# Nine instead of eight of 17 chunks by seven block products, with S1 = A21 + A22 summed by an accumulating DMA

## What was changed

FAST has nine pairs instead of eight, in each of passes 1 to 3. The signs of the form change: S1 is now A21 + A22. It isn't made by VectorE: where A21 was loaded, GpSimd issues a second transfer that adds A22 from memory (128x512, 256 KB) onto it, 27 in all. S1 so belongs to the group of raw blocks, which now has four blocks, and the group of sums has three (S2, S3, S4), made by two operations of VectorE. The product with S1 moves to the first group. Raw blocks of a fast chunk are read only once the sum has landed. GpSimd's transfers of the output are issued at two fixed chunks of the next pass, between the new ones. The buffer res moves to a place that the first pass uses for other data.

```diff
@@ -21,14 +21,18 @@
 
 G11, G21, G12, G22 = range(4)
 
-S1, S3, S2, S4 = range(4)
+S1 = A21
+S2, S3, S4 = range(3)
 T1, T3, T2, T4 = range(4)
 
 BA, BE, BF, BG, C11, C12, C21, C22 = range(8)
 
 
 
-FAST = (1, 3, 5, 7, 8, 10, 12, 13)
+FAST = (1, 2, 4, 6, 7, 9, 10, 12, 13)
+
+
+ADD_AT, FILL_AT = 3, 7
 
 
 def pass_of(c):
...
@@ -171,6 +177,9 @@
 
         def raw_in(eng, c):
             eng.wait_ge(raw_loaded[place(c)], 16 * sum(place(d) == place(c) for d in range(c + 1)))
+
+        def s1_in(eng, c):
+            eng.wait_ge(s1_loaded[place(c)], 16 * sum(place(d) == place(c) and fast(d) for d in range(c + 1)))
 
         def last_fast(p):
             return max(c for c in range(p * STEPS, (p + 1) * STEPS) if fast(c))
...
@@ -261,9 +270,9 @@
                 if n >= 3:
                     pool.wait_ge(t4L_ready, n - 2)
                 nc.gpsimd.tensor_tensor(Tf[:, T1], b12, b11, ALU.subtract).then_inc(tpart, 1)
-                nc.gpsimd.tensor_tensor(Tf[:, T3], b22, b12, ALU.add).then_inc(tpart, 1)
+                nc.gpsimd.tensor_tensor(Tf[:, T3], b22, b12, ALU.subtract).then_inc(tpart, 1)
                 pool.wait_ge(tpart, 3 * n + 1)
-                nc.gpsimd.tensor_tensor(Tf[:, T2], b22, Tf[:, T1], ALU.add).then_inc(tpart, 1)
+                nc.gpsimd.tensor_tensor(Tf[:, T2], b22, Tf[:, T1], ALU.subtract).then_inc(tpart, 1)
                 pool.wait_ge(tpart, 3 * n + 3)
                 nc.gpsimd.tensor_tensor(T4f[:, n % 3], b21, Tf[:, T2], ALU.subtract).then_inc(tf_ready, 1)
 
...
@@ -279,15 +288,22 @@
                 if s == PAIRS // 2:
                     pool.dma_start(out[0], xt[0]).then_inc(out_filled, 16)
 
-            for p in range(PASSES - 1):
-                pool.wait_ge(out_filled, 16 * (p + 1))
-                pool.wait_ge(complete, 4 * (p + 1))
-                pool.dma_start(out[p], res[:], accum_op=ALU.add).then_inc(out_stored, 16)
-                pool.wait_ge(out_stored, 16 * (p + 1))
-                if p + 1 < PASSES - 1:
-                    pool.dma_start(out[p + 1], xt[p + 1]).then_inc(out_filled, 16)
-                else:
-                    pool.dma_start(res[:], xt[p + 1]).then_inc(res_loaded, 16)
+            for c in range(STEPS, CHUNKS):
+                p = pass_of(c)
+                if fast(c):
+                    raw_in(pool, c)
+                    pool.dma_start(raw_of(c)[:, S1], adj[p, pair_of(c), :, A22], accum_op=ALU.add)\
+                        .then_inc(s1_loaded[place(c)], 16)
+                if c % STEPS == ADD_AT:
+                    pool.wait_ge(out_filled, 16 * p)
+                    pool.wait_ge(complete, 4 * p)
+                    pool.dma_start(out[p - 1], res[:], accum_op=ALU.add).then_inc(out_stored, 16)
+                if c % STEPS == FILL_AT:
+                    pool.wait_ge(out_stored, 16 * p)
+                    if p < PASSES - 1:
+                        pool.dma_start(out[p], xt[p]).then_inc(out_filled, 16)
+                    else:
+                        pool.dma_start(res[:], xt[p]).then_inc(res_loaded, 16)
 
         @block.scalar
         def _(act):
...
@@ -302,14 +318,15 @@
 
             def a_high(c):
                 g = first_group(c)
-                blocks = 3 if fast(c) else 4
                 raw_in(act, c)
+                if fast(c):
+                    s1_in(act, c)
                 slot_free(g)
-                nc.scalar.activation(high_of(g)[:, 0:blocks], raw_of(c)[:, 0:blocks], ACT.Copy).then_inc(aH_ready, 2)
+                nc.scalar.activation(high_of(g)[:, :], raw_of(c)[:, :], ACT.Copy).then_inc(aH_ready, 2)
                 if fast(c):
                     act.wait_ge(s_ready, sum(fast(d) for d in range(c)) + 1)
                     slot_free(g + 1)
-                    nc.scalar.activation(high_of(g + 1)[:, :], S[:], ACT.Copy).then_inc(aH_ready, 2)
+                    nc.scalar.activation(high_of(g + 1)[:, 0:3], S[:, 0:3], ACT.Copy).then_inc(aH_ready, 2)
 
             def xg_high(half):
                 b = slice(2 * half, 2 * half + 2)
...
@@ -355,6 +372,10 @@
             def finish_first():
 
                 act.wait_ge(bias_loaded, 16)
+
+                act.wait_ge(vL_ready, PAIRS)
+                act.wait_ge(tL_ready, len(FAST))
+                act.wait_ge(t4L_ready, len(FAST))
                 for j in range(4):
                     act.wait_ge(summed, 4 * first_group(STEPS - 1) + j + 1)
                     nc.scalar.activation(res[:, j], acc[:, j], ACT.Identity, bias=bias_s[:, j % 2:j % 2 + 1])\
...
@@ -405,28 +426,26 @@
                 n = sum(fast(d) for d in range(c))
                 r = raw_of(c)
                 raw_in(dve, c)
+                s1_in(dve, c)
                 if n:
                     dve.wait_ge(aL_ready, 2 * first_group(max(d for d in range(c) if fast(d))) + 4)
                 if pass_of(c) >= 2:
                     dve.wait_ge(complete, 4 * pass_of(c))
-                nc.vector.tensor_tensor(S[:, S1:S3 + 1], r[:, A21:A21 + 1].to_broadcast([P, 2, G]), r[:, A22:A11 + 1],
-                                        ALU.subtract).then_inc(spart, 1)
-                dve.wait_ge(spart, 2 * n + 1)
-                nc.vector.tensor_tensor(S[:, S2], r[:, A11], S[:, S1], ALU.subtract).then_inc(spart, 1)
-                dve.wait_ge(spart, 2 * n + 2)
-                nc.vector.tensor_tensor(S[:, S4], r[:, A12], S[:, S2], ALU.subtract).then_inc(s_ready, 1)
+                nc.vector.tensor_tensor(S[:, S2], r[:, S1], r[:, A11], ALU.subtract).then_inc(s2_ready, 1)
+                dve.wait_ge(s2_ready, n + 1)
+                nc.vector.tensor_tensor(S[:, S3:S4 + 1], r[:, A22:A12 + 1:A12 - A22],
+                                        S[:, S2:S2 + 1].to_broadcast([P, 2, G]), ALU.subtract).then_inc(s_ready, 1)
 
             def a_low(c):
                 g = first_group(c)
-                blocks = 3 if fast(c) else 4
                 dve.wait_ge(aH_ready, 2 * g + 2)
-                nc.vector.tensor_tensor(low_of(g)[:, 0:blocks], raw_of(c)[:, 0:blocks],
-                                        high_of(g)[:, 0:blocks].bitcast(f32), ALU.subtract).then_inc(aL_ready, 2)
+                nc.vector.tensor_tensor(low_of(g)[:, :], raw_of(c)[:, :], high_of(g)[:, :].bitcast(f32), ALU.subtract)\
+                    .then_inc(aL_ready, 2)
 
             def s_low(c):
                 g = first_group(c) + 1
                 dve.wait_ge(aH_ready, 2 * g + 2)
-                nc.vector.tensor_tensor(low_of(g)[:, :], S[:], high_of(g)[:, :].bitcast(f32), ALU.subtract)\
+                nc.vector.tensor_tensor(low_of(g)[:, 0:3], S[:, 0:3], high_of(g)[:, 0:3].bitcast(f32), ALU.subtract)\
                     .then_inc(aL_ready, 2)
 
             def xg_low(half):
...
@@ -662,19 +681,19 @@
                 high_terms(C21, of_t(c, T4), g, A22)
                 high_terms(BA, of_v(c, 0, 0), g, A11, first)
                 high_terms(C11, of_v(c, 1, 0), g, A12)
+                high_terms(BE, of_t(c, T1), g, S1, first)
                 pe.wait_ge(aL_ready, 2 * g + 2)
                 low_term(C21, of_t(c, T4), g, A22)
                 low_term(BA, of_v(c, 0, 0), g, A11, last)
-                low_term(C11, of_v(c, 1, 0), g, A12).then_inc(summed, 4)
+                low_term(C11, of_v(c, 1, 0), g, A12)
+                low_term(BE, of_t(c, T1), g, S1, last).then_inc(summed, 4)
                 pe.wait_ge(aH_ready, 2 * g + 4)
-                high_terms(BE, of_t(c, T1), g + 1, S1, first)
+                high_terms(BF, of_t(c, T2), g + 1, S2, first)
                 high_terms(BG, of_t(c, T3), g + 1, S3, first)
-                high_terms(BF, of_t(c, T2), g + 1, S2, first)
                 high_terms(C12, of_v(c, 1, 1), g + 1, S4)
                 pe.wait_ge(aL_ready, 2 * g + 4)
-                low_term(BE, of_t(c, T1), g + 1, S1, last)
+                low_term(BF, of_t(c, T2), g + 1, S2, last)
                 low_term(BG, of_t(c, T3), g + 1, S3, last)
-                low_term(BF, of_t(c, T2), g + 1, S2, last)
                 low_term(C12, of_v(c, 1, 1), g + 1, S4).then_inc(summed, 4)
 
             def transpose(s):
```

More of the change, by code:

```diff
@@ L96, in build @@
         aL = sb("aL", [P, 3, 4, G], f32r)
-        res = sb("res", [P, 4, G])
         bias_s = sb("bias_s", [P, FH])
@@ L127, in build @@
         aL3 = sb("aL3", [P, 4, G], f32r)
+        res = sb("res", [P, 4, G])
         S = sb("S", [P, 4, G])
@@ L139, in build @@
         raw_loaded = [sem(f"raw_loaded{i}") for i in range(4)]
+        s1_loaded = [sem(f"s1_loaded{i}") for i in range(4)]
         xg_half_loaded, res_loaded = sem("xg_half_loaded"), sem("res_loaded")
@@ L153, in build @@
         w3H_ready, w3L_ready = sem("w3H_ready"), sem("w3L_ready")
-        spart, s_ready = sem("spart"), sem("s_ready")
+        s2_ready, s_ready = sem("s2_ready"), sem("s_ready")
         aH_ready, aL_ready, summed = sem("aH_ready"), sem("aL_ready"), sem("summed")
```

## What the kernel has to compute

```python
h = jnp.maximum(_layernorm(x, axis=-1), 0.0)                 # x: 4096 x 256
support = jnp.concatenate((adj @ h, adj, L0_gnn_x), axis=1)   # adj: 4096 x 4096
out = x + support @ weight + bias                             # weight: 4608 x 256
```

## Baseline

| what | before |
| --- | --- |
| median of 3 runs | 401.47 us (401.31 to 402.89) |
| time of the profiled execution | 401.42 us |
| span of its profile | 399.6 us |
| PE busy | 393.8 us (99%) |
| DVE busy | 339.0 us (85%) |
| ACT busy | 197.9 us (50%) |
| POOL busy | 50.8 us (13%) |
| granted TensorE clock, mean | 0.998 |
| chain that ended last | PE 90%, DVE 5%, DMA 3%, issue 1% |
| PE busy from 105 to 390 us | all 285 us |
| queue q1 (loads by SyncE) | 80.48 MB, 53.6% of 16 engines' span |
| queue q0 (GpSimd) | 7.34 MB, 6.9% of 16 engines' span |

### One profiled run, no edit

One profiled execution on the slowest core, in us unless ns is written; L12 is line 12 of the kernel. 1 busy time (PEld: TensorE's weight loads), 2 busy tenths in 40 slices (PEclk: granted clock), 3 DMA queues, 4 the chain that ended last, 5 costly groups with the idle time before them and its releaser, 6 DMA issues.

```text
span 399.6 us, 4893 instructions
## 1 busy us (share of the span) xinstructions
PE 393.8 (99%) x1840; PEld 326.6 (82%) x1840; DVE 339.0 (85%) x384; ACT 197.9 (50%) x168; POOL 50.8 (13%) x143
## 2 busy tenths in 40 slices
PE   8999999999999999999999999999999999999996
PEld 7888888888888888888888888888888888888884
DVE  3999988888776988889976999889886999889884
ACT  4554543643637655454483355455481455475520
POOL 3185413632500000000000100000000100000000
PEclk9999999999999999999999999999999999999999
DMA  7958564874626997545556697635663996525202
GB/s 256 411 204 311 215 261 159 318 261 165 231 105 235 285 410 284 198 168 206 216 195 226 147 364 278 265 105 212 221 259 151 232 372 239 210 105 215 102 0 105
DMA packets 16134, 88.91 MB, mean 222 GB/s; under 512 B 1856, under 2 KB 1856, under 8 KB 6976
## 3 DMA queue, kind: packets, MB, share of 16 engines
q1 hardware_dynamic: 15120, 80.48, 53.6%
q0 software_dynamic: 704, 7.34, 6.9%
q10 hardware_dynamic: 288, 0.79, 0.7%
HBM read 84.41 MB, written 7.34 MB: 230 GB/s over the span
## 4 chain that ended last, share of the span: by engine, by line
PE 90%; DVE 5%; DMA 3%; issue 1%; ACT 0%; SPq 0%; ACTq 0%; DVEq 0%
PE acc L597 28%; PE acc L598 28%; PE acc L601 28%; DMA raw<-xg 2%; PE acc L706 1%; PE acc L701 1%; PE acc L702 1%; DMA X<-xn 1%; PE acc L687 1%; DVE bn L441 1%; DVE aL L423 1%; DVE hL L465 1%; DVE vf L478 1%; DVE aL L435 1%; DVE xc L456 0%
## 5 line engine op out<-in xcount | busy, mean ns | idle before, releaser
L597 PE MATMUL acc<-aH,V 128*128 128x512 f32 x448 | 176.8, 395 | 0.0
L598 PE MATMUL acc<-aH,V 128*128 128x512 f32 x448 | 175.4, 391 | 0.0
L308 ACT ACTIVATE aH<-raw 128x2048 fp32r<-128x2048 f32 (+1 forms) x67 | 118.1, 1762 | 70.4 <-PE acc L601 70.0
L423 DVE TENSOR_TENSOR aL<-raw,aH 128x2048 fp32r<-128x2048 f32 (+1 forms) x67 | 139.3, 2095 | 9.5 <-ACT aH L308 9.5
L601 PE MATMUL acc<-aL,V 128*128 128x512 f32 x448 | 128.4, 391 | 0.2 <-DVE aL L423 0.2
L601 PEld LDWEIGHTS acc<-aL,V 128*128 128x128 f32 x448 | 84.0, 188 | 18.9 <-DVE aL L423 0.6
L597 PEld LDWEIGHTS acc<-aH,V 128*128 128x128 f32 x448 | 84.2, 188 | 17.6 <-issue 0.2
L598 PEld LDWEIGHTS acc<-aH,V 128*128 128x128 f32 x448 | 84.2, 188 | 17.3
L312 ACT ACTIVATE aH<-S 128x2048 fp32r<-128x2048 f32 x24 | 46.1, 1919 | 48.6 <-PE acc L601 31.0
L429 DVE TENSOR_TENSOR aL<-S,aH 128x2048 fp32r<-128x2048 f32 x24 | 54.9, 2289 | 11.9 <-ACT aH L312 11.9
L412 DVE TENSOR_TENSOR S<-raw 128x1024 f32<-128x1024 f32 x24 | 29.4, 1226 | 4.5 <-DMA raw<-adj 2.2
(11 more groups left out here) (62 smaller groups left out, 264.2 us busy)
## 6 DMA issues: line engine op xcount, KB each, us to landing
raw<-adj SPq DMA_DIRECT2D x64, 1024.0 KB, 5.0
X<-xn SPq DMA_DIRECT2D x16, 256.0 KB, 5.4
w2s<-w SPq DMA_DIRECT2D x16, 256.0 KB, 2.8
raw<-xg SPq DMA_DIRECT2D x3, 1024.0 KB, 6.3
out<-res POOLq DMA_DIRECT2D x3, 1024.0 KB, 8.4
res<-xt POOLq DMA_DIRECT2D x1, 1024.0 KB, 7.6
out<-res SPq DMA_DIRECT2D x4, 256.0 KB, 2.5
raw<-xg ACTq DMA_DIRECT2D x1, 512.0 KB, 6.8
```

What stands on the lines that cost most here:

```text
L308: nc.scalar.activation(high_of(g)[:, 0:blocks], raw_of(c)[:, 0:blocks], ACT.Copy).then_inc(aH_ready, 2)
L423: nc.vector.tensor_tensor(low_of(g)[:, 0:blocks], raw_of(c)[:, 0:blocks], high_of(g)[:, 0:blocks].bitcast(f32), ALU.subtract).then_inc(aL_ ...
L597: nc.tensor.matmul(acc[:, bank], weights[0], high_of(g)[:, b], start=first, stop=False)
L598: return nc.tensor.matmul(acc[:, bank], weights[1], high_of(g)[:, b], start=False, stop=False)
```

## Expected

TensorE was taken to bound the kernel, issuing without a gap outside the start and the tail. From 401.47 us, minus 2.04 for nine products, plus 0.6 for a wait, came 400.0 us, range 399.1 to 402.6.

## Measured

New time over old: 1.0292, so slower.

| what | before | after |
| --- | --- | --- |
| median | 401.78 us (6 runs) | 414.78 us (6 runs, 410.31 to 419.37) |
| time of the profiled execution | 401.42 us | 414.94 us |
| span of its profile | 399.6 us | 413.1 us |
| PE busy | 393.8 us | 397.2 us |
| DVE busy | 339.0 us | 332.3 us |

The kernel became slower: the ratio is 1.0292, 95% interval 1.0266 to 1.0319.

What follows compares the result with a forecast made beforehand.

Steps and rivals of the forecast that it cites:

- The saving: Passes 1 to 3: one more fast chunk each takes away 9 products of 0.226 us, 2.04 us, all on the path.
- VectorE is not the limit: VectorE gets lighter: one operation of the 0.69 us kind goes in each fast chunk.
- The landing of the transfer: GpSimd's new accumulating transfer of 256 KB was estimated at 4 to 7 us, with other loads in flight.
- The wait at the start of pass 1: TensorE waits there once for the low part of chunk 18, 0 to 2 us, taken as 0.6.
- The step that failed: Steady part: raw blocks in four places and VectorE running ahead should hide the later transfers; no cost in the sum.
- The way to the other side: Slow GpSimd transfers: five fast-chunk groups in three passes start about 0.3 us late, 404 us; slower by over 0.5%: 0.15.

## Looking back

### Why the prediction was wrong

I had predicted 400.0 us (399.1 to 402.6), likeliest no difference beyond 0.5%. The kernel took 414.78 us, against 401.78.

**Main cause.** The kernel lost 13 us because VectorE stood waiting for the new transfer with other work behind it. The accumulating transfer that makes S1 puts a second hop of 3.9 to 9.2 us (median 5.6) behind the load of each fast chunk. VectorE works in order and waits for it at the sums of chunk c + 1, ahead of the low part of chunk c, which had long been ready to be made. TensorE needs that low part, and the load of chunk c + 4 needs it too, to have its place free. So a late sum delays a later load, and that one a later sum. TensorE waited 10.1 us in passes 1 to 3, and two of the waits were followed by a stretch at half the clock, 3.4 us more. With the transfers kept and only VectorE's order turned, low part first, the kernel took 401.16 us instead of 414.78, though the transfers then landed at a median of 6.6 us. With the sum made by VectorE and 23 of the transfers issued all the same but waited for by no sum, it took 399.49 us. How much of the loss comes straight from low parts that TensorE waited for, and how much by way of delayed loads, no run separates; the delayed loads are read from the timelines.

**The saving: right.** I said that nine products of 0.226 us go, 2.04 us, which is a ratio of 0.9949. The kernel with VectorE's sum and idle transfers measured 0.9948 (0.9932 to 0.9964). With eight pairs instead of nine and the transfers kept, the kernel took 417.94 us, 3.2 us more than with nine.

**VectorE is not the limit: right.** Its busy time fell from 339.0 to 332.3 us, and with S1 added by VectorE itself, at 350.2 us busy, the kernel still took 400.09 us. The accumulating transfer relieved an engine that needed no relief.

**The landing of the transfer, 4 to 7 us: undersized.** The first one took 8.0 us, the slowest 9.2. I priced it from transfers of GpSimd of other kinds, which copy 1 KB or add to the output. By the page "DMA: Bandwidth & Descriptors" of the Trainium skill, section on the SWDGE path, a transfer of 256 KB would be estimated at 2.6 us; none of GpSimd's transfers of that size was that fast (3.3 us the fastest plain copy, 3.9 the fastest adding one), and the measurement decides.

**The wait at the start of pass 1, 0 to 2 us, 0.6 in my sum: right place, undersized.** It was 3.3 us, and I left out what follows a wait: TensorE ran at a granted clock of 0.50 for a stretch after it, and again after a wait in pass 3, about 1.7 us lost each time.

**The step that failed** is "In the steady part raw blocks lie in four places and VectorE runs ahead, so the later transfers should hide." That step put all later waits at nothing. Of 10.1 us of waits only 3.3 were at the start of pass 1. With the low part of chunk 18 made first, at that one place, the kernel still took 417.88 us (412.62 to 420.91): the wait there was gone and others, up to 4.4 us, came in its place. I had looked at one stretch of pass 1, where VectorE was ahead, and took its lead for a constant. It depends on when the loads are issued, and those are issued by VectorE's own progress, which the change made wait for loads. Loads are also held back at the start of passes 2 and 3, in the kernel before too, since VectorE finishes the output of the pass before, then makes sums, and only then the low part that frees a place. In pass 3 TensorE waited 2.3 us behind such a place. In pass 2 the low part of chunk 38 was held until 247.84 us by the sums of chunk 39; chunk 42's load went out at 247.87, its sums began at 266.69, and TensorE waited 1.7 us. With low parts first, the same load went out at 238.62.

**The way to the other side, 404 us,** named the right direction and a part of the mechanism, late fast chunks in all passes, but as a fixed 0.3 us for each group. It left out the feedback and the clock, and came to a fifth of the loss (2.5 of 13 us).

### What to carry to other kernels

When a longer transfer is put in front of an operation, ask what stands behind that operation in its engine's order, and whether the next load waits for any of it: then the delay can come back at each turn of the ring, and a slack that is read at one place is no bound. Make first what has its inputs, then what waits for a transfer. Taking work from an engine that is not the limit gave nothing here, so its price in latency would have had to be zero.

### What the runs showed of the hardware

An accumulating transfer from memory onto SBUF took 6.5 us of packet time of the 16 engines per MB, a plain copy on the same queue 3.6, and the loads issued by SyncE 2.7. The new traffic slowed the loads a little: with nine pairs and the sum on VectorE their median landing was 5.8 us, with 23 idle transfers beside them 6.1 us, though the new transfers of 256 KB then took 6.8 us themselves, and with all 27 and the low parts first 6.7 us. The page "DMA: Bandwidth & Descriptors" of the Trainium skill says, under "Issuing engines are not separate DMA queues", that transfers of all issuers share the 16 engines and interleave; a spread from 3.9 to 11.3 us among transfers of one size, in the kernel with the low parts first, agrees with it, but no run here shows the interleaving by itself.

In the changed kernel a wait of TensorE of 3.3 us in pass 1 and one of 2.3 us in pass 3 were each followed by a stretch of 3.4 us at 1.2 GHz (granted clock 0.50). The kernel before had the full clock, 1.00, in both stretches. The time of the kernel with these waits spread over 9 us from run to run, that of the kernel with idle transfers over 0.5 us.
